# Linear attention in groups of 512 tokens: keys and queries of the next group are made inside the current one

## What was changed

- k and q of group g+1 are made by TensorE inside group g (k and q before the context of group g, v after it), and k of group g+1 is turned there too. Before, k and the queries and values were also made there, but turned and reduced in group g+1.
- VectorE takes the maxima and the sums of the queries of group g+1 ahead of masking the context of group g, and finishes q of group g+1 ahead of the mix of group g. Both `split_low` and the normalisation of group g-1 follow the mix.
- ScalarE copies the turned keys (before: VectorE). Its order within a group stays, but for the square of y, which moves ahead and to a later group.
- VectorE loses four small or medium operations: two scalings are folded into the operations after them, and the LayerNorm's two multiplications become four of 64 columns. The LayerNorm's bias is added to x once, by GpSimd, at the start of the stage.

```diff
--- before.py
+++ after.py
@@ -521,13 +521,13 @@
             y_st = sbl("y_st", [P, 4, TPG])
 
             mem_ps = sem("l0_mem_ps")
-            l0_setup, qvk_low = sem("l0_setup"), sem("l0_qvk_low")
+            l0_setup, qvk_low, x_biased = sem("l0_setup"), sem("l0_qvk_low"), sem("l0_x_biased")
             QVK_HIGH, MEM_KV = 1, 2
             w_high_e = sem("l0_experts_w_high")
-            x_copied, k_ps, qv_ps = sem("l0_x_copied"), sem("l0_k_ps"), sem("l0_qv_ps")
+            x_copied, k_ps, queries_ps, values_ps = (sem(f"l0_{n}") for n in ("x_copied", "k_ps", "queries_ps", "values_ps"))
             k_max, k_exped, v_copied = sem("l0_k_max"), sem("l0_k_exped"), sem("l0_v_copied")
             q_shifted, q_exped, q_ready = sem("l0_q_shifted"), sem("l0_q_exped"), sem("l0_q_ready")
-            kt_ps, kt_copied, ktm_copied = sem("l0_kt_ps"), sem("l0_kt_copied"), sem("l0_ktm_copied")
+            kt_ps, kt_copied = sem("l0_kt_ps"), sem("l0_kt_copied")
             ctx_ps, ctx_ready, mix_ps, mix_ready = (sem(f"l0_{n}") for n in ("ctx_ps", "ctx_ready", "mix_ps", "mix_ready"))
             qt_ps, qt_copied, y_ps = sem("l0_qt_ps"), sem("l0_qt_copied"), sem("l0_y_ps")
             y_sq_in, y_sq, y_var, y_rstd = sem("l0_y_sq_in"), sem("l0_y_sq"), sem("l0_y_var"), sem("l0_y_rstd")
@@ -575,7 +575,7 @@
                                              w_stage[:, n * CHUNK0:(n + 1) * CHUNK0], ACT.Copy,
                                              scale=WEIGHT_SCALE).then_inc(w_high_e, 1)
 
-                    def group(g, first=False, last_group=False):
+                    def group(g, square_of=None, last_group=False):
                         act.wait_ge(k_max, g + 1)
                         for b in range(2):
                             nc.scalar.activation(k_exp[:, b, 0:N], kp[:, b, :], ACT.Exp, scale=UNSCALE,
@@ -586,24 +586,28 @@
                         act.wait_ge(q_shifted, g + 1)
                         nc.scalar.activation(q_tok[:, :, :, :], q_tok[:, :, :, :], ACT.Exp,
                                              scale=UNSCALE).then_inc(q_exped, 1)
-                        act.wait_ge(qv_ps, g + 1)
+                        if square_of is not None:
+                            square(square_of)
+                        act.wait_ge(values_ps, g + 1)
                         nc.scalar.activation(v_tok[:, :, :], v_ps, ACT.Copy, scale=UNSCALE).then_inc(v_copied, 1)
                         if not last_group:
                             nc.scalar.copy(x_grp[:, :], x16[:, bass.ds((g + 1) * GTOK, GTOK)]).then_inc(x_copied, 1)
                         split_high(g, 0)
                         act.wait_ge(kt_ps, g + 1)
                         nc.scalar.copy(kt_mem[:, :, :], ps[0:MEM, 4, 0:2 * HID0].rearrange(
-                            "p (b d) -> p b d", b=2)).then_inc(ktm_copied, 1)
-                        if not first:
-                            square(g - 1)
+                            "p (b d) -> p b d", b=2)).then_inc(kt_copied, 1)
+                        nc.scalar.copy(kt[:, :, :], ps[:, 3, :].rearrange(
+                            "p (t d) -> p t d", t=TPG)).then_inc(kt_copied, 1)
                         act.wait_ge(qt_ps, g + 1)
                         nc.scalar.copy(q_ch[:, :], ps[:, 7, :]).then_inc(qt_copied, 1)
                         split_high(g, 1)
 
-                    group(0, first=True)
-                    with act.Fori(1, GROUPS - 1) as g:
-                        group(g)
-                    group(GROUPS - 1, last_group=True)
+                    group(0)
+                    group(1)
+                    with act.Fori(2, GROUPS - 1) as g:
+                        group(g, square_of=g - 2)
+                    group(GROUPS - 1, square_of=GROUPS - 3, last_group=True)
+                    square(GROUPS - 2)
                     square(GROUPS - 1)
 
                 @block.tensor
@@ -621,16 +625,15 @@
                                                     start=(part == 0), stop=(part == 1))
                         last.then_inc(k_ps, 1)
 
-                    def queries_values(tiles):
-                        for t in tiles:
-                            for w in range(2):
-                                for part in range(2):
-                                    last = nc.tensor.matmul(qv[:, w, t, :], x_grp[:, t * P:(t + 1) * P],
-                                                            qvk16[:, part, w * HID0:(w + 1) * HID0],
-                                                            start=(part == 0), stop=(part == 1))
+                    def project(w):
+                        for t in range(TPG):
+                            for part in range(2):
+                                last = nc.tensor.matmul(qv[:, w, t, :], x_grp[:, t * P:(t + 1) * P],
+                                                        qvk16[:, part, w * HID0:(w + 1) * HID0],
+                                                        start=(part == 0), stop=(part == 1))
                         return last
 
-                    def group(g, last_group=False):
+                    def turn_keys(g):
                         pe.wait_ge(k_exped, g + 1)
                         for b in range(2):
                             for j in range(2):
@@ -639,6 +642,8 @@
                             last = nc.tensor.transpose(ps[0:MEM, 4, b * P:(b + 1) * P],
                                                        k_exp[:, b, N:], idn[:, :])
                         last.then_inc(kt_ps, 1)
+
+                    def group(g, last_group=False):
                         pe.wait_ge(q_ready, g + 1)
                         for t in range(TPG):
                             last = nc.tensor.transpose(ps[:, 7, t * P:(t + 1) * P],
@@ -646,9 +651,9 @@
                         last.then_inc(qt_ps, 1)
                         if not last_group:
                             keys(g + 1)
+                            project(0).then_inc(queries_ps, 1)
                         pe.wait_ge(v_copied, g + 1)
-                        pe.wait_ge(kt_copied, g + 1)
-                        pe.wait_ge(ktm_copied, g + 1)
+                        pe.wait_ge(kt_copied, g * 2 + 2)
                         for b in range(2):
                             o = ps[:, 5, b * P:(b + 1) * P]
                             for j in range(2):
@@ -657,14 +662,14 @@
                             last = nc.tensor.matmul(o, v_mem[:, :], kt_mem[:, b, :], start=False, stop=True)
                         last.then_inc(ctx_ps, 1)
                         if not last_group:
-                            queries_values((0, 1))
+                            project(1).then_inc(values_ps, 1)
                         pe.wait_ge(ctx_ready, g + 1)
                         for b in range(2):
                             last = nc.tensor.matmul(ps[:, 6, b * C:(b + 1) * C], ctx_t[:, b, :], out_w[:, :],
                                                     start=True, stop=True)
                         last.then_inc(mix_ps, 1)
                         if not last_group:
-                            queries_values((2, 3)).then_inc(qv_ps, 1)
+                            turn_keys(g + 1)
                         pe.wait_ge(mix_ready, g + 1)
                         pe.wait_ge(qt_copied, g + 1)
                         for t in range(TPG):
@@ -675,13 +680,19 @@
 
                     pe.wait_ge(qvk_low, 1)
                     keys(0)
-                    queries_values(range(TPG)).then_inc(qv_ps, 1)
+                    project(0).then_inc(queries_ps, 1)
+                    project(1).then_inc(values_ps, 1)
+                    turn_keys(0)
                     with pe.Fori(0, GROUPS - 1) as g:
                         group(g)
                     group(GROUPS - 1, last_group=True)
 
                 @block.gpsimd
                 def _(pool):
+                    pool.wait_ge(loaded["l0"], want["l0"])
+                    nc.gpsimd.tensor_tensor(x_tok[:, :, :], x_tok[:, :, :],
+                                            ln_rows[:, 2, :].unsqueeze(1).broadcast_to((P, NT, C)),
+                                            ALU.add).then_inc(x_biased, 1)
                     with pool.Fori(0, GROUPS) as g:
                         pool.wait_ge(y_var, g + 1)
                         nc.gpsimd.tensor_tensor(y_st[:, 3, :], y_st[:, 2, :],
@@ -709,8 +720,8 @@
                         c.link(nc.vector.tensor_tensor(y, ps[:, 6, 256:512].rearrange("p (t c) -> p t c", t=TPG),
                                                        rows(0), ALU.add))
                         c.link(nc.vector.tensor_reduce(y_st[:, 0, :], y, AX.X, ALU.add, negate=True))
-                        c.link(nc.vector.tensor_scalar(y_st[:, 0, :], y_st[:, 0, :], 1.0 / C, None, ALU.mult))
-                        nc.vector.tensor_tensor(y, y, wide4(y_st[:, 0, :]), ALU.add).then_inc(y_sq_in, 1)
+                        nc.vector.scalar_tensor_tensor(y, wide4(y_st[:, 0, :]), 1.0 / C, y, ALU.mult,
```

(68 more changed lines are left out.)

## The program it belongs to

```python
x_ext = concatenate([x.reshape(b, c, n), memory], axis=2)
qkv = einsum('oc,bcn->bon', W_qkv, x_ext)
q, k, v = split(qkv, 3, axis=1)
q = softmax(to_heads(q), axis=2) * SCALE          # over the 16 channels of a head
k = softmax(to_heads(k), axis=3)                  # over the 256 + 16 tokens
context = einsum('bhdn,bhen->bhde', k, v)
out = einsum('bhde,bhdn->bhen', context, q)
y = einsum('oc,bcn->bon', W_out, out) + b_out
y = (y - mean) / sqrt(var + EPS) * ln_g + ln_b    # over the 64 channels
x = x + y
```

## Where the time went without the edit

| | |
|---|---|
| time, median of 3 runs | 1161.23 us (1160.45 to 1165.26) |
| the profiled execution's own time | 1166.9 us, span 1165.1 us |
| granted TensorE clock, mean of the span | 0.829 |
| busy share of the span | PE 78%, DVE 64%, ACT 54%, POOL 24% |

### One profiled run, no edit

How to read it: one execution, slowest core, us unless ns; L and a number is a source line. 1 busy time by engine, 2 the same in 40 slices (tenths; PEclk the granted TensorE clock), 3 DMA queues, 4 the chain that set the end, 5 groups by cost and what they waited for, 6 DMA issues and landing times. The chain is left out here.

```text
span 1165.1 us, 21857 instructions
## 1 busy us (share of the span) xinstructions
PE 906.3 (78%) x6760; PEld 592.6 (51%) x6760; DVE 743.0 (64%) x1939; ACT 633.5 (54%) x1286; POOL 275.4 (24%) x304
## 2 busy tenths in 40 slices
PE   4688714599999953768888958997868999957297
PEld 2566511399999943646666633433532333325232
DVE  6588779644444436868888876776685444436754
ACT  4434320144444434678888845875656777746253
POOL 2000020377777743210000010012130000025100
PEclk9555555599999986569999987997787999979599
DMA  3222042011111120001101100000100000000000
GB/s 112 60 61 62 25 67 57 12 26 26 24 25 24 25 84 12 37 10 56 54 36 54 46 19 1 1 0 24 33 1 1 1 0 0 0 21 1 1 0 37
DMA packets 25266, 33.07 MB, mean 28 GB/s; under 512 B 11376, under 2 KB 14422, under 8 KB 24814
## 3 DMA queue, kind: packets, MB, share of 16 engines
q1 hardware_dynamic: 20206, 27.50, 8.1%
q0 software_dynamic: 4992, 4.67, 2.0%
HBM read 19.31 MB, written 4.91 MB: 21 GB/s over the span
## 5 line engine op out<-in xcount | busy, mean ns | idle before, releaser
L1044 ACT ACTIVATE hid_stage<-ps,b_col_sb 128x512 f32<-128x512 f32 x192 | 123.0, 684 | 47.1 <-PE ps L985 46.9
L1673 DVE SCALAR_TENSOR_TENSOR routed_hid_stage<-ps,routed_act_stage 128x512 f32<-128x512 f32 (+1 forms) x117 | 70.5, 602 | 112.3 <-ACT routed_act_stage L1457 112.3
L1457 ACT ACTIVATE routed_act_stage<-ps 128x512 f32<-128x512 f32 x117 | 69.9, 598 | 95.8 <-PE ps L1746 95.8
L1756 PE MATMUL ps<-w_sb,routed_hid_stage 128*128 x936 | 117.4, 269 | 0.0
L1746 PE MATMUL ps<-routed_x_stage,w_sb 128*128 128x256 f16 x858 | 114.7, 276 | 0.6 <-ACT routed_x_stage L1465 0.6
L1756 PEld LDWEIGHTS ps<-w_sb,routed_hid_stage 128*128 128x128 f32 x936 | 113.6, 192 | 1.4
L985 PE MATMUL ps<-x_sb,w_sb 128*128 (+1 forms) x384 | 105.0, 392 | 5.2 <-ACT hid_stage L1044 5.2
L1002 PE MATMUL ps<-hid_stage,w_sb 128*64 128x512 f32 x384 | 105.4, 627 | 0.0
L401 POOL TENSOR_TENSOR st_sb<-st_sb,neg_half_sb 128x4 f32 (+1 forms) x32 | 37.5, 1173 | 267.0 <-DVE st_sb L396 267.0
L1510 POOL DMA_INDIRECT routed_got_stage<-expert_rows,take_stage x78 | 80.5, 1032 | 81.5 <-DVE give_stage L1650 58.0
L1077 DVE TENSOR_TENSOR gated_stage<-ps,rt_sb 128x512 f32<-128x512 f32 x64 | 44.2, 691 | 87.1 <-PE ps L1017 86.7
(11 more groups left out here) (382 smaller groups left out, 1898.1 us busy)
## 6 DMA issues: line engine op xcount, KB each, us to landing
w_stage_sb<-f_w SPq DMA_DIRECT2D x32, 176.0 KB, 3.1
x_sb<-w_sb SPq DMA_DIRECT2D x16, 256.0 KB, 2.4
rt_sb<-vals_stage SPq DMA_DIRECT2D x16, 256.0 KB, 2.3
rel_bias_sb<-bias_bands SPq DMA_DIRECT2D x16, 128.0 KB
w_stage_sb<-f_w SPq DMA_DIRECT2D x14, 128.0 KB, 3.0
w_sb<-f_w SPq DMA_DIRECT2D x1, 1536.0 KB
routed_got_stage<-expert_rows,take_stage POOLq DMA_INDIRECT x78, 2.5
expert_out<-routed_rows_stage,give_stage POOLq DMA_INDIRECT x78, 2.2
```

Of the source, the lines that this page charges most:

```text
L1044: nc.scalar.activation(hid[:, n % RING, :], ps[:, n % H_BANKS, :], func, bias=b1_col[:, b:b + 1], scale=UNSCALE).then_inc(h_act, 1)
L1457: nc.scalar.activation(act_h[:, n, :], ps[:, H1 + (q + n) % 2, :], ACT.Silu, scale=UNSCALE).then_inc(h_act, 1)
L1673: last = nc.vector.scalar_tensor_tensor(hid[:, q % 2, n, 0:full], ps[:, H3 + (q + n) % 2, 0:full], UNSCALE, act_h[:, n, 0:full], ALU.mult, ...
L1756: last = nc.tensor.matmul(ps[:, Y + q % 2, h * C:(h + 1) * C], hid[:, q % 2, n, a * BLK + h * P:a * BLK + (h + 1) * P], w2[:, bass.ds(e * ...
```

## Expected

A new ring through the weight chunk was taken to bound each linear-attention group at 13.3 us against 12.9; 2 to 3 us from that plus 1 to 2 us of filling and draining led to 1165 us, within 1155 to 1172.

## Measured

The kernel now needs 0.9% more time.

The changed kernel takes 1173.74 us (median of 9 runs, 1171.6 to 1176.11) against 1162.75 us for the kernel before (10 runs beside them): the ratio is 1.009, with a 95% interval of 1.0075 to 1.0105. It is slower by 11 us.

A forecast was written before the change was run, and what follows sets the result against it.

The forecast's parts named there:

- VectorE loses about 1.5 us of work per group: Linear attention: key copy off VectorE (0.68 us), folded scalings and shorter LayerNorm save about 1.5 us a group, by estimate.
- The change removes the turn-taking of TensorE and VectorE: Linear attention: the two engines stop waiting for each other in turns, so by work alone a group could take about 11.5 us.
- A ring through the weight chunk takes the gain: Linear attention: VectorE's second `split_low`, reload, ScalarE's second split, exponentials and query sums form a cycle of 13.3 us per group.
- three terms: Ring per group: ScalarE's exponentials 2.1 and split 0.8 us; VectorE, query sums to second `split_low`, 6.8; load with issues 3.7.
- The ring costs 0.4 us over the old group in some six groups, 2 to 3 us: Linear attention: a group takes 13.3 us against 12.9 before, for some six groups, 2 to 3 us in all.
- Filling and draining add 1 to 2 us: Ends of the deeper pipeline: 1 to 2 us more, as the last group's LayerNorm waits behind that of the group before.
- The sum has the ring, the filling and the draining, and nothing else: Whole kernel: ring 2 to 3 us, filling and draining 1 to 2 us; no other stage changes.
- The other side: Early loads leave the ring open: group 11.5 us, eight groups return 11 us, about 1151 us; faster by over 0.5%: chance 0.15.

## Review

### Why the prediction was wrong

**The main cause** of the 11 us is a ring, a cycle of waits across engines, that the new order closes through the two-chunk staging of the expert weights. Of the 10.3 us that the stage got longer by the trace, it accounts for about 5; GpSimd's new addition at the start accounts for 3.3. VectorE's second `split_low` (the low half of a weight chunk) is now the last operation of its group; only then may the chunk be reloaded; ScalarE's second `split_high` (the high half of the chunk) waits for that load; ScalarE's exponentials of the next k and q stand behind that split; VectorE's query sums, and all that follows them up to the next second `split_low`, stand behind the exponentials. By the trace the ring takes 3.84 us for the load, 2.80 for ScalarE and 7.41 for VectorE, 14.1 us per group, where a group took 12.9 us before. With both `split_low` moved ahead of the query sums a group took 12.0 us and the kernel 1155.4 us, 18 us less than the changed one; with only ScalarE's second split moved behind the exponentials a group took 12.5 to 12.9 us and the kernel 1167.4 us.

Point by point:

- *VectorE loses about 1.5 us of work per group.* Right: its busy time per group fell from 11.0 to 9.6 us.
- *The change removes the turn-taking of TensorE and VectorE, so that work alone would allow 11.5 us.* Not shown, and in part wrong. With both `split_low` moved ahead of the query sums a group took 12.0 us, near the 11.5, but TensorE was busy only 9.28 us of it and VectorE 9.51. The two still took turns: VectorE waited 0.91 us for the keys of the next group, and TensorE 2.67 us for the masked context. The closeness of the two numbers is luck. In the changed kernel the ring hid this.
- *A ring through the weight chunk takes the gain.* The mechanism was right, and moving either end of it shortened the group. This step failed in its size, 13.3 us put against 14.1 measured. Of its three terms VectorE's stretch from the query sums to the second `split_low` was mis-sized: 7.4 us against 6.8. It had been worked out as a difference, all of VectorE's work less what was thought saved and less the maxima and the centring. The trace of the changed kernel has it directly (stretch, its length, then busy time of TensorE, its weight loads and VectorE):

```profile
104.52:111.93 7.41, 6.12 (x32) 5.28 (x32) 6.38 (x18) 1.27 (x3) 1.01 (x1) 0.53 0.17 48
```

VectorE was busy 6.38 us in it, where 6.0 was put, and idle 1.0 us, where 0.8 was put. The load was 3.84 us against 3.7, ScalarE's part 2.80 against 2.9.

- *The ring costs 0.4 us over the old group in some six groups, 2 to 3 us.* It was five groups of 13.9 to 14.1 us, 1.1 us over the old mean each; with the shorter first and last interval, the seven intervals of the masks came out 5.0 us longer. A small error in a ring is paid in every round.
- *Filling and draining add 1 to 2 us, since the last group's LayerNorm waits behind that of the group before.* The number is right, at the upper end: 2.0 us, 0.36 up to the first mask, bar the stall of the next point, and 1.66 behind the last mask. That is luck, since the reason given was not what cost. With both `split_low` moved away from behind the mix, and the order of the two LayerNorms kept, the part behind the last mask took 10.15 us, no longer than the 10.29 us before. So it was the two splits there, 0.88 and 0.89 us, that cost.
- *The sum has the ring, the filling and the draining, and nothing else.* This step failed too. The addition of the LayerNorm bias to all of x, given to GpSimd, stood in the sum at nothing, without a reason. It ran for 4.5 us while VectorE made the low half of the q, k and v weights, on which the first projection waits, and that operation grew from 0.56 to 4.41 us. With the addition left out it took 0.56 us again and the stage was 3.1 us shorter. The Trainium skill, "SBUF — State Buffer", section "Who interferes with whom", says that a VectorE instruction with two SBUF inputs contends with a GpSimd instruction that reads SBUF, and that the ports they share are an exclusive lock. The trace agrees: the VectorE operation reads two SBUF tiles, started 0.51 us after GpSimd's, and ended 0.42 us after it.
- *The other side: the loads come early enough and the kernel takes about 1151 us.* That was not this kernel. With both `split_low` moved ahead of the query sums it took 1155.4 us, which is on that side: the ring, and not the rest of the new order, took the gain.

So the forecast of 1165 us was 8.7 us below the measured 1173.7. GpSimd's addition is 3.3 us of that, the ring 2.6 (5.0 us where six groups of 0.4 were put), filling and draining about 0.5. A further 1.5 us lie in the starting point: the forecast rests on a median of three runs of the kernel before, 1161.23 us, and ten runs gave 1162.75. Another 0.7 us are the difference between the stage in two single executions (10.3 us) and the medians (11.0 us); the runs do not resolve them.

### What to carry to other kernels

When work of the next group is pulled into this one, follow each shared buffer round through all engines' program orders: a reload that used to have slack joins the critical ring when its release moves to the end of one engine's group while its use still stands ahead of the urgent work on another. Work that frees a buffer belongs in a stall of its engine, here the 3 us in which VectorE waited for the exponentials, and work that only consumes a late load belongs behind what others wait for. Price an operation moved to GpSimd by what VectorE runs beside it, not by GpSimd's idle time.

### What the runs showed of the hardware that was not expected

TensorE's granted clock moved between its two levels within a single group. From the first mask to the last it was 0.54 of full speed on the mean in the kernel before, with TensorE busy 75.3 of 90.2 us, and 0.61 in the changed kernel, with TensorE busy 71.0 of 95.1 us. It was not the same in every group: in the kernel before it was 0.50, the 1.2 GHz level, from 61 to 74 us of the span, and 0.69 in this group (TensorE busy first, granted clock third from the end):

```profile
86.79:99.38 12.59, 8.87 (x48) 6.67 (x47) 10.99 (x26) 5.63 (x16) 1.01 (x1) 0.69 0.24 70
```

By windows of the changed kernel:

```profile
90.00:91.00 1.00, 0.00 (x0) 0.00 (x0) 0.57 (x1) 1.00 (x3) 0.00 (x0) 0.50 0.00 0
...
97.00:98.00 1.00, 1.00 (x9) 0.76 (x7) 1.00 (x2) 0.00 (x0) 0.00 (x0) 0.56 0.54 169
98.00:99.00 1.00, 0.15 (x3) 0.00 (x0) 0.96 (x3) 0.35 (x1) 0.00 (x0) 1.00 0.00 0
99.00:100.00 1.00, 0.00 (x0) 0.00 (x0) 0.97 (x3) 1.00 (x3) 0.00 (x0) 1.00 0.76 206
100.00:101.00 1.00, 0.78 (x5) 0.66 (x6) 0.93 (x3) 0.64 (x2) 0.00 (x0) 1.00 0.45 155
101.00:102.00 1.00, 1.00 (x5) 0.88 (x6) 0.21 (x1) 0.31 (x1) 0.00 (x0) 0.65 0.00 0
102.00:104.00 2.00, 2.00 (x13) 1.46 (x11) 0.00 (x0) 2.00 (x10) 0.00 (x0) 0.50 0.00 0
```

```profile
100.22 0.71 PE L660 MATMUL ps<-kt_stage,v_tok_stage 128*128 128x128 f32 x4 [2.07 <-ACT kt_stage L599]
...
101.27 1.22 PE L660 MATMUL ps<-kt_stage,v_tok_stage 128*128 128x128 f32 x4
```

The level did not simply follow the wait of the moment. TensorE stood idle from 90 to 91 us at 0.50; it was busy from 91.7 to 98.2 us, and the clock rose near the end of that stretch. While TensorE then waited for the key copies the clock stood at 1.00, the 2.4 GHz level. The first four matmuls of the context took 0.71 us, and about a microsecond later the next four, of the same form, took 1.22 us at the lower level. With both `split_low` moved ahead of the query sums, TensorE was busy 9.28 of 12.0 us at 0.69.

So the length of the context step depends on how much of it falls into the faster part. It was 3.0 us here. With ScalarE's second `split_high` moved behind the exponentials it was 3.6 us: there the first four matmuls took 1.00 us, and the clock was down to 0.50 within half a microsecond of their start at 96.66:

```profile
97.00:98.00 1.00, 1.00 (x6) 0.78 (x4) 0.62 (x2) 1.00 (x6) 0.00 (x0) 0.50 0.05 11
```

Those 0.6 us are most of what was missing from the 12.0 us expected for a group of that kernel.
